# The quantised feed-forward layer rebuilt: weights quantised in the norm block on ACT and POOL, sixteen rows in one stretch, the last subtraction and cast of a row on ACT

## The chip, the cores and the metric

The kernel runs on one core of one Trainium2 chip. The metric is device time in microseconds (us) of one launch; the time before is the median of three runs. Engines are called as in the profile: PE (TensorE), PEld (its weight loads), DVE (VectorE), ACT (ScalarE), POOL (GpSimd), SP (SyncE, which issues the DMAs here).

## The reference

A stack of four attention and four feed-forward layers on x of 16 batch elements x 128 tokens x 256 features, each added to x with a gate. The layer that the change rewrites is the first feed-forward layer, with activations quantised to 8 bits and weights to -1, 0, 1:

```python
def act_quant(x):
    scale = 127.0 / jnp.clip(jnp.max(jnp.abs(x), axis=-1, keepdims=True), EPS)
    return jnp.clip(jnp.round(x * scale), -128.0, 127.0) / scale
def weight_quant(w):
    scale = 1.0 / jnp.clip(jnp.mean(jnp.abs(w)), EPS)
    return jnp.clip(jnp.round(w * scale), -1.0, 1.0) / scale
def bitlinear(x, w):
    return jnp.einsum('bsd,hd->bsh', act_quant(x), weight_quant(w))
# x + tanh(g_ffn[0]) * bitlinear(silu(bitlinear(n, w1)) * bitlinear(n, w3), w2),  n = layernorm(x), hidden width 704
```

The attention before it (32 heads of 8 features, with rotary positions) is touched in the order of its work.

## The kernel before

X stays in SBUF as [128 tokens, 16 batch elements, 256]. The program is a list of blocks; each block gives every engine its own instruction stream, and engines meet only at semaphores and at the end of a block.

The quantised layer was two entries of the list. `norm_block(2, "quant")` normalises the 16 rows on DVE (L358), takes each token's largest magnitude (L382), scales and rounds by adding MAGIC = 1.5 x 2^23 (L388), clips (L392), subtracts MAGIC again (L393), PE turns the rows (L416) and ACT copies them as bf16 to XQT (L426). SP loads the weights of a later layer meanwhile. `quant_block` then works on its own weights, which came with an earlier prefetch: DVE sums magnitudes in three parts (L2244), PE adds over partitions (L2178), DVE forms mean and step, scales and rounds (L2254), clips (L2258), and writes bf16 WB (L2261). Only then does the row loop begin. It is a hardware loop of four turns with four rows each (a row is one batch element). POOL copies the turn's inputs to XS (L2172). For a row:

- PE: gate and up products (L2188), 8 matmuls into three PSUM banks chosen by the row's parity; the products of row b+1 are ahead of the turning of row b
- ACT: SG = silu(gate x scale) (L2230)
- DVE: H = up x scale x SG (L2266), largest magnitude (L2273), six small operations (L2274 to L2280), scale and round to Y (L2282), clip (L2283), subtract and cast to HQ (L2286)
- PE turns HQ (L2196), ACT copies to HT (L2225), PE projects down (L2203), DVE adds to X (L2291), one row late.

In `small_attention` each engine walks the same table of stages per batch element. NS = 8 slots make a period; OFF gives the slot of each stage and ORDER the sequence of the stages that share a slot. With kind "rope", `turn_av` and `attended` stand in slots 2 and 3, `score` in every even slot. On DVE `attended` (L1039, L1047) divides the turned values (PE, L814) by their sums, and `score` takes two maxima of score banks (L997).

`Chain` counts instructions of an engine on a semaphore: `step` counts one, `settle` waits for all counted, `link` is both.

## Time and profile before

| | us |
|---|---|
| median of 3 runs (lowest, highest) | 2657.47 (2652.13, 2659.86) |
| the profiled execution, its own time | 2646.94 |
| its span, first to last instruction | 2645.2 |
| mean granted TensorE clock | 0.923 of full |
| PE busy / DVE / ACT / POOL | 2303.1 / 1648.5 / 1109.7 / 693.7 |

The profile comes from one execution. A row of the timeline is one instruction, or several of one line merged, with its start from the span's beginning, its duration, and in brackets how long the engine stood idle before it and what released it. L numbers are lines of the kernel before. A merged row's duration covers the instructions from the first's start to the last's end.

### The profile page before, as it was taken

What the parts mean: (1) busy time and instruction counts of PE and PEld (TensorE: products, weight loads), DVE (VectorE), ACT (ScalarE), POOL (GpSimd) and SP (SyncE); (2) the same over time, 40 slices, a digit from 0 to 9 for tenths busy, and PEclk for the clock granted to TensorE, in tenths of its full rate; (3) what the DMA queues carried; (4) which work ended last, traced back from release to release, by engine and by line L of the source; (5) the groups of instructions that cost most, each with busy time, mean ns of one, the idle gap of its engine ahead of it and who ended that gap; (6) DMA issues with size and microseconds to landing.
All of it is one profiled execution on the core that took longest, in us unless ns stands there. A gap on an engine that the chain in (4) does not pass through costs nothing. (4 is left out here: it accounts for less than half of the span.)

```text
span 2645.2 us, 46716 instructions
## 1 busy us (share of the span) xinstructions
PE 2303.1 (87%) x16030; PEld 1853.8 (70%) x16031; DVE 1648.5 (62%) x3846; ACT 1109.7 (42%) x2327; POOL 693.7 (26%) x622
## 2 busy tenths in 40 slices
PE   5999835699999499989789999969949996989998
PEld 3666523599999377768779989958837775846667
DVE  5677576666667644456768878856756774522227
ACT  2555513344444155522367777742215662111221
POOL 2000000133232100022345555532145432510014
PEclk7999966799999699999999999989969996989999
DMA  2000030200000100000100000000000004121112
GB/s 84 6 6 4 6 121 0 106 5 9 8 5 1 64 1 1 1 6 1 67 30 5 10 5 1 1 34 1 1 4 6 6 3 168 74 98 46 46 42 82
DMA packets 36585, 77.11 MB, mean 29 GB/s; under 512 B 8801, under 2 KB 29921, under 8 KB 33330
## 3 DMA queue, kind: packets, MB, share of 16 engines
q1 hardware_dynamic: 33330, 66.36, 7.0%
q0 software_dynamic: 3072, 8.39, 0.9%
q8 instruction: 105, 1.72, 0.3%
q14 instruction: 78, 0.64, 0.1%
HBM read 58.22 MB, written 16.52 MB: 28 GB/s over the span
## 5 line engine op out<-in xcount | busy, mean ns | idle before, releaser
L997 DVE TENSOR_REDUCE nmax<-PS 128x4 f32<-128x512 f32 (+1 forms) x320 | 169.1, 578 | 172.4 <-PE PS L746 166.9
L1119 ACT ACTIVATE pT<-PS 128x512 f32<-128x512 f32 x256 | 150.0, 600 | 42.1 <-PE PS L769 40.9
L233 POOL TENSOR_TENSOR LNR<-LNV,MHALF 128x4 f32<-128x4 f32 (+4 forms) x48 | 41.4, 862 | 446.6 <-DVE LNV L227 445.6
L2644 PE MATMUL PS<-EXP_routed,XT_routed 128*128 x312 | 143.3, 603 | 2.3 <-DVE XT_routed L2721 2.3
L2032 ACT ACTIVATE H<-PS 128x512 f32<-128x512 f32 x64 | 38.2, 597 | 231.1 <-PE PS L1963 231.1
L416 PE MATMUL PS<-IDENT,xn 128*128 128x128 f32 x224 | 46.2, 396 | 92.4 <-DVE xn L358 48.8
L790 PE MATMUL PS<-pT,vs 128*32 128x128 f32 (+1 forms) x2048 | 123.9, 286 | 0.5 <-ACT avT L1129 0.4
L1251 POOL TENSOR_TENSOR WREG<-WREG,STAT 128x512 f32<-128x512 f32 x64 | 66.6, 1040 | 217.6 <-DVE STAT L1371 217.6
L614 POOL TENSOR_TENSOR hrstd<-hvar,MHALF 128x16 f32<-128x16 f32 x32 | 92.5, 2908 | 109.5 <-DVE hvar L961 109.5
L1101 ACT CAST qT<-PS 128x512 fp32r<-128x512 f32 x96 | 56.2, 586 | 153.2 <-PE PS L705 153.0
L1963 PE MATMUL PS<-XHI,WHI 128*128 128x512 f32 x256 | 102.3, 400 | 12.1 <-POOL WLO L2041 11.7
L416 PEld LDWEIGHTS PS<-IDENT,xn 128*128 128x128 f32 x224 | 42.8, 214 | 95.3 <-DVE xn L358 51.1
L2086 DVE TENSOR_TENSOR H<-H,PS 128x512 f32<-128x512 f32 x64 | 44.0, 687 | 98.7 <-ACT H L2032 98.2
L2727 DVE TENSOR_TENSOR H_routed<-H_routed,PS 128x512 f32<-128x512 f32 x39 | 26.8, 687 | 124.1 <-PE PS L2644 124.1
L1454 ACT CAST PHI<-PS 128x512 fp32r<-128x512 f32 x64 | 37.6, 587 | 158.5 <-PE PS L1328 158.5
L2644 PEld LDWEIGHTS PS<-EXP_routed,XT_routed 128*128 128x128 f32 x312 | 60.1, 194 | 62.6 <-issue 60.8
L1376 DVE TENSOR_REDUCE STAT<-PS 128x4 f32<-128x512 f32 x64 | 44.0, 687 | 93.3 <-PE PS L1317 93.1
L1963 PE MATMUL PS<-XHI,WLO 128*128 128x512 f32 x256 | 101.8, 398 | 0.0
L1963 PE MATMUL PS<-XLO,WHI 128*128 128x512 f32 x256 | 101.1, 395 | 0.0
L746 PEld LDWEIGHTS PS<-kT,qT 24*128 24x128 f32 (+1 forms) x1024 | 69.9, 194 | 38.3 <-issue 35.2
L1587 POOL TENSOR_TENSOR STAT<-STAT,MHALF 128x4 f32<-128x4 f32 x64 | 64.5, 1007 | 106.5 <-DVE STAT L1718 106.5
L1841 ACT ACTIVATE WREG<-PS,STAT 128x128 f32<-128x128 f32 x256 | 90.8, 374 | 2.5 <-DVE STAT L1751 2.5
(400 smaller groups left out, 7537.3 us busy)
## 6 DMA issues: line engine op xcount, KB each, us to landing
EXP_routed<-experts SPq DMA_DIRECT2D x8, 1536.0 KB, 11.5
WREG<-weights SPq DMA_DIRECT2D x4, 1536.0 KB, 8.1
rows_in<-ZERO SPq DMA_DIRECT2D x1, 4992.0 KB, 16.2
XG_routed<-rows_in SPq DMA_DIRECT2D x39, 128.0 KB, 2.0
rows_out<-Y_routed SPq DMA_DIRECT2D x39, 128.0 KB, 1.7
WREG<-weights SPq DMA_DIRECT2D x2, 2129.0 KB, 10.8
WREG<-weights SPq DMA_DIRECT2D x2, 2048.5 KB, 9.5
WREG<-wo SPq DMA_DIRECT2D x2, 2048.0 KB, 7.6
```

What stands on the lines that cost most here:

```text
L416: ins = pe.transpose(PS[2 * (g % 2) + k][:, b * P:(b + 1) * P], XN[:, g * GROUP + b, k * P:(k + 1) * P], IDENT[:, :])
L614: pool.tensor_tensor(hrstd[:, n, :], hvar[:, n, :], MHALF[:, 0:NH], ALU.pow).then_inc(rstd_out.sem, 1)
L746: ins = pe.matmul(PS[n % 2][:, c * P:(c + 1) * P], qT[rows, r, 4 * half + c, :], kT[rows, r, 4 * half + c, :], start=not causal, stop=True ...
L790: ins = pe.matmul(dst, v1[:, r, h, :], pT[:, u % PB, c * P:(c + 1) * P], start=True, stop=True, skip_group_check=True)
L997: ins = dve.tensor_reduce(dst, S[:, :, lo:hi], AX, ALU.max, negate=True)
L1101: act.copy(dst, PS[5][:, :]).then_inc(qkT_sb.sem, 1)
L1119: act.activation(pT[:, u % PB, :], PS[2 + u % 2][:, :], ACT.Exp, scale=float(HD) ** -0.5).then_inc(p_exp.sem, 1)
L1251: pool.tensor_tensor(pr, pr, psums[:, t % 2, :].unsqueeze(2).broadcast_to([P, 4, P]), ALU.mult).then_inc(p_norm.sem, 1)
L1587: pool.tensor_tensor(qrstd[:, t % 2, :], qvar[:, t % 2, :], MHALF[:, 0:4], ALU.pow).then_inc(rstd_out.sem, 1)
L1841: ins = act.activation(PR[:, t % 2, cols], PS[0][:, cols], ACT.Exp, bias=nmax[:, t % 2, c:c + 1], accum_out=psums[:, t % 2, c:c + 1])
L1963: ins = pe.matmul(bank[:, :], gate_or_up(wt, a, which, k, f), xt[:, t % 2, k, :], start=(k == 0 and m == 0 and not (mod and which == 0)), ...
L2644: ins = pe.matmul(bank[:, :], XT[:, c % 3, k, :], EXP[:, bass.ds(off + (which * GU + k * UH), UH)], start=(k == 0), stop=(k == KD - 1))
```

## The change

- `quant_layer` joins the two blocks: they share an area of SBUF, so that WB and HQ exist during the norm block.
- In the norm block ACT takes the three parts' magnitudes with sums (into WB as scratch), PE adds them up, DVE forms mean and step ahead of its maxima, ACT scales and rounds the parts in place, POOL clips them, ACT subtracts MAGIC and writes WB; POOL clears HQ first. The subtraction on the activations (L393) moves into ACT's copy after the turn.
- The row loop is one stretch of 16 rows without a hardware loop and without the copies on POOL; two rows' products are ahead of the first turning. Scales cg and cu are formed once for all rows.
- On DVE a row has three small operations instead of six, Y is double-buffered, and the last subtraction with the cast to HQ goes to ACT as an activation with a bias.
- In the rope attention `attended` stands ahead of `score` in ORDER.
- MOD_END goes from 8 to 7, as the list has one entry less. SHIFT holds the two bias constants.

```diff
+                    ch.step(pool.memset(SHIFT[:, 0:1], MAGIC))
+                    ch.step(pool.memset(SHIFT[:, 1:2], -MAGIC))
...
+            if quant:
+                begin(1, w_abs=1, w_mean=1, w_step=1, w_round=3, w_clip=3)
+                qs, WB, HQ, wsum, wmean, wstep = mine
+                parts = [(w(qs, n)[:, :], WB[:, lo:hi]) for n, lo, hi in QPARTS]
...
+                        dve.wait_ge(w_mean.sem, w_mean.at(0, 1))
+                        ch.link(dve.tensor_scalar(wmean, PS[7][:, 0:3], 1.0 / (HID0 * DIM), 1e-5, ALU.mult, ALU.max))
+                        dve.reciprocal(wstep, wmean).then_inc(w_step.sem, 1)
...
-                            ch.link(dve.tensor_scalar(part, part, MAGIC + 127.0, MAGIC - 128.0, ALU.min, ALU.max))
-                            dve.tensor_scalar(part, part, MAGIC, None, ALU.subtract).then_inc(xn_ready.sem, 1)
+                            dve.tensor_scalar(part, part, MAGIC + 127.0, MAGIC - 128.0, ALU.min, ALU.max).then_inc(xn_ready.sem, 1)
...
+                elif quant:
+                    @block.gpsimd
+                    def _(pool):
+                        pool.memset(HQ[:, :, :], 0.0)
+                        for n, (raw, _) in enumerate(parts):
+                            pool.wait_ge(w_round.sem, w_round.at(0, n + 1))
+                            pool.tensor_scalar(raw, raw, MAGIC + 1.0, MAGIC - 1.0, ALU.min, ALU.max).then_inc(w_clip.sem, 1)
...
+                    if quant:
+                        pe.wait_ge(w_abs.sem, w_abs.at(0, 1))
+                        pe.matmul(PS[7][:, 0:3], ONES[:, :], wsum, start=True, stop=True).then_inc(w_mean.sem, 1)
...
-                    dst = XQT if quant else XNT
+                    if quant:
+                        act.wait_ge(w_loaded[qs].sem, 32)
+                        for n, (raw, whole) in enumerate(parts):
+                            ins = act.activation(whole, raw, ACT.Abs, accum_out=wsum[:, n:n + 1])
+                        ins.then_inc(w_abs.sem, 1)
+                        act.wait_ge(w_step.sem, w_step.at(0, 1))
+                        for n, (raw, _) in enumerate(parts):
+                            act.activation(raw, raw, ACT.Identity, scale=wstep[:, n:n + 1], bias=SHIFT[:, 0:1]).then_inc(w_round.sem, 1)
+                        for n, (raw, whole) in enumerate(parts):
+                            act.wait_ge(w_clip.sem, w_clip.at(0, n + 1))
+                            act.activation(whole, raw, ACT.Identity, bias=SHIFT[:, 1:2])
...
-                            act.copy(dst[:, k, g * GT:(g + 1) * GT], PS[2 * (g % 2) + k][:, :]).then_inc(xnT_sb.sem, 1)
+                            src, mine_ = PS[2 * (g % 2) + k][:, :], slice(g * GT, (g + 1) * GT)
+                            if quant:
+                                act.activation(XQT[:, k, mine_], src, ACT.Identity, bias=SHIFT[:, 1:2]).then_inc(xnT_sb.sem, 1)
+                            else:
+                                act.copy(XNT[:, k, mine_], src).then_inc(xnT_sb.sem, 1)
...
-                    ORDER = ("turn_max", "score", "score_t", "av", "turn_av", "attended", "copy_x", "add", "pad_max", "turn", "heads",
+                    ORDER = ("turn_max", "attended", "score", "score_t", "av", "turn_av", "copy_x", "add", "pad_max", "turn", "heads",
...
-        def quant_block(s, tg):
-            begin(TURNS, dve_step=STEPS, act_step=STEPS, copied=1, gu_ps=GROUP, silu_done=GROUP, h_done=GROUP,
-                  o_tok=GROUP, pT_ps=GROUP, pT_sb=GROUP, down_ps=GROUP, x_done=GROUP, rstd_in=1)
-            begin(1, s_ps=1, s_sub=1, gained=1, p_exp=1)
+        QPARTS = (("w1", 0, KD * HID0), ("w3", KD * HID0, 2 * KD * HID0), ("w2", 2 * KD * HID0, WIDTH[1]))
+        def quant_layer(s, tg, prefetch):
+            WB = tile("WB", [P, WIDTH[s]], BF16)
+            HQ = tile("HQ", [P, 2, HID0P], BF16)
+            wsum, wmean, wstep = STAT[:, 0:3], STAT[:, 4:7], STAT[:, 8:11]
+            norm_block(prefetch, "quant", mine=(s, WB, HQ, wsum, wmean, wstep))
+            quant_block(tg, WB, HQ, wmean)
+        def quant_block(tg, WB, HQ, wmean):
+            begin(1, dve_step=STEPS, act_step=STEPS, gu_ps=BATCH, silu_done=BATCH, h_done=BATCH,
+                  o_tok=BATCH, pT_ps=BATCH, pT_sb=BATCH, down_ps=BATCH, x_done=BATCH, rstd_in=1, p_exp=1, h_clip=BATCH)
...
-            WB = tile("WB", [P, WIDTH[s]], BF16)
-            XS = tile("XS", [P, KD, GT])
...
-            XSB = XS[:, 0, :].bitcast(BF16).rearrange("p (k t) -> p k t", k=KD)
...
-            H, Y = tile("H", [P, HID0])[:, :], tile("Y", [P, HID0])[:, :]
-            HQ, HT = tile("HQ", [P, 2, HID0P], BF16), tile("HT", [P, 2, HID0P], BF16)
+            H, Y = tile("H", [P, HID0])[:, :], tile("Y", [P, 2, HID0])
+            HT = tile("HT", [P, 2, HID0P], BF16)
+            cg, cu = tile("cg", [P, BATCH]), tile("cu", [P, BATCH])
...
+            wgain = STAT[:, 12:13]
...
+                    def gate_up(b):
...
+                            pe.wait_ge(h_done.sem, h_done.at(0, b - 1))
...
+                                    ins = pe.matmul(hidden_bank(b, n, c), XQT[:, k, tok], m[:, k, lo:hi],
...
+                    def turn_hidden(b):
+                        pe.wait_ge(o_tok.sem, o_tok.at(0, b + 1))
+                        if b:
+                            pe.wait_ge(pT_sb.sem, pT_sb.at(0, b))
...
+                    def project_down(b):
+                        pe.wait_ge(pT_sb.sem, pT_sb.at(0, b + 1))
+                        if b:
+                            pe.wait_ge(x_done.sem, x_done.at(0, b))
...
+                    gate_up(0)
+                    gate_up(1)
+                    for b in range(BATCH):
+                        if b + 2 < BATCH:
+                            gate_up(b + 2)
+                        turn_hidden(b)
+                        project_down(b)
...
+                    act.wait_ge(rstd_in.sem, rstd_in.at(0, 1))
+                    ch = Chain(act, act_step)
...
+                    def hidden_out(b):
+                        act.wait_ge(h_clip.sem, h_clip.at(0, b + 1))
+                        if b >= 2:
+                            act.wait_ge(pT_ps.sem, pT_ps.at(0, b - 1))
+                        act.activation(HQ[:, b % 2, 0:HID0], Y[:, b % 2, :], ACT.Identity, bias=SHIFT[:, 1:2]).then_inc(o_tok.sem, 1)
+                        act.wait_ge(pT_ps.sem, pT_ps.at(0, b + 1))
+                        if b >= 2:
+                            act.wait_ge(down_ps.sem, down_ps.at(0, b - 1))
+                        act.copy(HT[:, b % 2, :], PSB[6][:, 0:HID0P]).then_inc(pT_sb.sem, 1)
...
+                    for b in range(BATCH):
+                        act.wait_ge(gu_ps.sem, gu_ps.at(0, b + 1))
+                        for c, (lo, hi) in enumerate(halves):
+                            ins = act.activation(SG[:, b % 2, lo:hi], hidden_bank(b, 0, c), ACT.Silu, scale=cg[:, b:b + 1])
+                            if c == 0:
+                                ch.step(ins)
+                        ins.then_inc(silu_done.sem, 1)
+                        if b:
+                            hidden_out(b - 1)
+                    hidden_out(BATCH - 1)
+                    ch.close()
...
+                    ch = Chain(dve, dve_step)
+                    ch.step(dve.tensor_scalar(cu[:, :], AQ[:, :], wmean[:, 1:2], None, ALU.mult))
+                    ch.step(dve.tensor_scalar(wgain, wmean[:, 2:3], TG[:, tg:tg + 1], None, ALU.mult))
+                    dve.tensor_scalar(cg[:, :], AQ[:, :], wmean[:, 0:1], None, ALU.mult).then_inc(rstd_in.sem, 1)
...
+                    def hidden(b):
+                        dve.wait_ge(silu_done.sem, silu_done.at(0, b + 1))
...
+                        dve.wait_ge(h_done.sem, h_done.at(0, b + 1))
...
+                        ch.link(dve.tensor_scalar(hmax, hmax, 1e-5, 1.0 / 127.0, ALU.max, ALU.mult))
+                        ch.step(dve.tensor_scalar(hout[:, b % 2:b % 2 + 1], hmax, wgain, None, ALU.mult))
+                        ch.link(dve.reciprocal(hinv, hmax))
+                        y = Y[:, b % 2, :]
...
+                            dve.wait_ge(o_tok.sem, o_tok.at(0, b - 1))
+                        ch.link(dve.tensor_scalar(y, H, hinv, MAGIC, ALU.mult, ALU.add))
+                        dve.tensor_scalar(y, y, MAGIC + 127.0, MAGIC - 128.0, ALU.min, ALU.max).then_inc(h_clip.sem, 1)
...
+                    def add_out(b):
+                        dve.wait_ge(down_ps.sem, down_ps.at(0, b + 1))
+                        dve.scalar_tensor_tensor(out=X[:, b, :], in0=PS[7][:, 0:DIM], scalar=hout[:, b % 2:b % 2 + 1], in1=X[:, b, :],
...
+                    for b in range(BATCH):
+                        hidden(b)
+                        if b:
+                            add_out(b - 1)
+                    add_out(BATCH - 1)
+                    ch.close()
...
-        MOD_END = 8
+        MOD_END = 7
...
-            lambda: norm_block(2, "quant"),
-            lambda: quant_block(1, 4),
+            lambda: quant_layer(1, 4, 2),
```

Of the old row loop only the new lines are shown; what they replace is described above and stands in the code.

## Rows read from the trace of the kernel before

**Rows 1.** Busy time by stretch, 328 to 498 us; columns: stretch, length, each engine, clock, DMA.

```profile
328.00:353.00 25.00, 6.52 (x32) 6.28 (x32) 20.37 (x46) 4.58 (x8) 0.61 (x2) 0.54 0.32 126
...
367.00:395.00 28.00, 15.65 (x79) 8.96 (x80) 18.93 (x47) 8.36 (x13) 1.41 (x1) 0.68 0.05 15
```

**Rows 2.** Timeline, norm block and start of quant block: start us, us, engine, line, work, idle.

```profile
328.71 5.26 DVE L358 TENSOR_SCALAR xn<-X,LNM,LNR 128x256 f32<-128x256 f32 x16 [0.90 <-PEq L479]
...
334.01 4.42 DVE L382 TENSOR_REDUCE aux<-xn 128x16 f32<-128x4096 f32 x1
...
344.29 0.69 DVE L393 TENSOR_SCALAR xn<-xn 128x1024 f32<-128x1024 f32 x1
...
345.04 6.52 PE L416 MATMUL PS<-IDENT,xn 128*128 128x128 f32 x32 [18.68 <-DVE xn L393]
...
352.55 4.81 DVE L2244 TENSOR_REDUCE STAT<-WREG 128x1 f32<-128x1408 f32 x3 [3.57 <-PEq L338]
...
366.96 4.68 PE L2188 MATMUL PS<-WB,XS 128*128 128x512 bf16 x16 [8.96 <-DVE WB L2261]
```

**Rows 3.** Timeline, the first inner row and the end of the last row.

```profile
370.56 1.07 DVE L2266 SCALAR_TENSOR_TENSOR H<-PS,STAT,SG 128x512 f32<-128x512 f32 x2 [3.56 <-ACT SG L2230]
...
372.66 0.15 DVE L2274 TENSOR_SCALAR STAT<-STAT 128x1 f32<-128x1 f32 x1
...
373.47 0.59 DVE L2282 TENSOR_SCALAR Y<-H,STAT 128x704 f32<-128x704 f32 x1
...
374.65 0.53 DVE L2286 TENSOR_SCALAR HQ<-Y 128x704 bf16<-128x704 f32 x1
...
375.09 1.07 DVE L2266 SCALAR_TENSOR_TENSOR H<-PS,STAT,SG 128x512 f32<-128x512 f32 x2
...
375.31 0.82 PE L2196 MATMUL PS<-IDENTB,HQ 128*128 128x128 bf16 x6 [3.67 <-DVE HQ L2286]
...
376.17 0.80 ACT L2225 COPY HT<-PS 128x768 bf16<-128x768 bf16 x1 [3.49 <-PE PS L2196]
...
377.10 1.46 PE L2203 MATMUL PS<-WB,HT 128*128 128x256 bf16 x6 [0.96 <-ACT HT L2225]
...
480.23 0.48 DVE L2291 SCALAR_TENSOR_TENSOR X<-PS,STAT,X 128x256 f32 x1 [3.05 <-PE PS L2203]
```

**Rows 4.** Timeline, TensorE in the first group of four rows.

```profile
378.35 2.55 PE L2188 MATMUL PS<-WB,XS 128*128 128x512 bf16 x8
...
383.42 1.36 PE L2188 MATMUL PS<-WB,XS 128*128 128x512 bf16 x8
```

**Rows 5.** TensorE busy and granted clock, a stretch of a later stage.

```profile
1342.00:1344.00 2.00, 1.41 (x9) 1.00 0.00 0
```

**Rows 6.** Timeline, a copy on POOL beside a two-constant operation on DVE.

```profile
384.95 1.41 POOL L2172 COPY XS<-XNT 128x1024 bf16 x1 [31.15 <-PE PS L2188]
...
385.50 1.24 DVE L2283 TENSOR_SCALAR Y<-Y 128x704 f32<-128x704 f32 x1
```

**Rows 7.** Groups by line and shape, POOL then ACT: busy us, mean ns.

```profile
L598 POOL TENSOR_SCALAR WREG<-WREG,TG 128x256 f32<-128x256 f32 x2 | 2.0, 976 | 0.0
...
L593 POOL MEMSET vs<- 128x3072 f32 x2 | 5.3, 2657 | 0.0
...
L2005 ACT CAST WHI<-WREG 128x1536 fp32r<-128x1536 f32 x8 | 11.8, 1470 | 0.6 <-PEq L479 0.3 <-PEq L338 0.3
...
L1841 ACT ACTIVATION_READ_ACCUMULATOR WREG<-PS,STAT 128x1 f32 x256 | 54.4, 213 | 0.0
...
L2230 ACT ACT_TABLE_LOAD x4 | 5.1, 1283 | 23.4 <-DVE STAT L2297 23.4
```

**Rows 8.** Timeline in the first attention, DVE then PE; wait of line 814's matmuls.

```profile
288.69 1.29 DVE L997 TENSOR_REDUCE nmax<-PS 128x4 f32<-128x512 f32 x2
...
290.62 0.63 PE L814 MATMUL PS<-IDENT,avT 128*128 128x128 f32 x4 [0.99 <-DVE otok L1047]
...
  DVE otok L1047: 14.7, 14
```

More of the change, by code:

```diff
@@ L134, in build @@
         quant_step = count("quant_step")
+        h_clip = count("h_clip")
+        w_abs, w_mean, w_step, w_round, w_clip = (count(n) for n in ("w_abs", "w_mean", "w_step", "w_round", "w_clip"))
         modb_loaded = count("modb_loaded")
@@ L325, in _, with norm_block @@
                     act.sem_inc(act_step.sem, STEPS - 1)
-        def norm_block(prefetch, kind="plain", tg=None, rows=None, loads=None, stats=False):
+        def norm_block(prefetch, kind="plain", tg=None, rows=None, loads=None, stats=False, mine=None):
             rms, quant = kind == "rms", kind == "quant"
@@ L2205, in project_down @@
                         ins.then_inc(down_ps.sem, 1)
-                    with pe.Fori(0, TURNS) as i:
-                        pe.wait_ge(copied.sem, copied.at(i, 1))
-                        gate_up(i, 0)
-                        for b in range(GROUP):
-                            if b + 1 < GROUP:
-                                gate_up(i, b + 1)
-                            turn_hidden(i, b)
-                            project_down(i, b)
+                    gate_up(0)
+                    gate_up(1)
```

90 lines of the change are left out of this document (3 added, 87 removed).

## The prediction, made before the change ran

> **What bounds the kernel now.** I read the span and the granted clock first, then the busy table by stretch, then the timeline of the quantised feed-forward layer (which the change rewrites) and of the first attention (of which it reorders one entry), then the groups by shape for operations that the layer does not have yet. One core runs everything, so every microsecond by which a stage ends sooner comes off the span, if the next stage does not wait for something else; the layer's next stage only needs X.
>
> The layer lasts from 328.7 us to 480.7 us: norm block to 352.5, weight work on DVE until TensorE's first gate-and-up product at 366.96, then 16 inner rows (one batch element each) until the last addition at 480.23 + 0.48 [rows 2, 3]. The reader is to see three things. In the norm block DVE is busy 20.4 of 25 us while PE, ACT and POOL do little [rows 1]. From 352.55 to 366.96 DVE works alone on weights that landed long before, and PE stands idle [rows 2]. In the row loop no engine is full: in 28 us DVE works 18.9, PE 15.7, ACT 8.4, at a mean clock of 0.68 [rows 1]. Row to row DVE needs 375.09 - 370.56 = 4.53 us plus some 0.4 for the addition (0.48 in its row, a tenth overlapped), so 4.92 [rows 3]. But 113.7 us over 4 turns is 28.4 per turn, and 4 x 4.92 is 19.7: 8.7 us per turn are drain and refill, because the hardware loop ends each group of four rows before the next one starts.
>
> **Part 1, weights and norm together.** The change moves the weights' sums of magnitudes, scaling and final subtraction to ACT, their clipping to POOL, and puts all three into the norm block. On ACT a 128x1536 pass takes 1.47 us and the read of an accumulator 0.213 [rows 7]; three passes of 1408 to 1536 columns with sums are at most 4.9 us. They run from 328.7 to 333.6 beside DVE's 16 normalisations (5.26 us, to 334.0) [rows 2]. Mean, PE's small product and two tiny DVE operations then hold DVE until about 334.8: +0.8 us on the path. ACT scales three parts until 339; POOL starts the first clip near 336.2.
>
> What does a POOL clip cost? The trace has none of this size. The only operation of its kind is 128x256 in 0.976 us; POOL's 3072-column memset runs at 2.657/3072 = 0.86 ns a column [rows 7]. The low bound puts the extra columns at that rate: 0.976 + 1152 x 0.86 ns = 2.0, 2.0 and 2.1 us, 6 in all. The high bound scales the whole 0.976 by columns: 5.4, 5.4, 5.9, 16.6 in all. Nothing excludes either; I take the middle, 11 us.
>
> The clips run beside DVE's work, and that is not free. At 384.95 POOL copied for 1.41 us, and a DVE operation with two constants that started at 385.50 took 1.24 us, ending 0.4 us after the copy; the group's usual time is 0.53 (the removed L2286 of the same size shows it) [rows 3, 6]. So such DVE operations and a POOL instruction exclude each other, whoever started first. The Trainium skill, SBUF — State Buffer, section "Who interferes with whom", says so as a rule: the shared port pair is an exclusive lock for a whole instruction, taken by DVE's tensor_scalar in its two-port mode and never by tensor_reduce. By that rule, the trace agrees; without it the sum below would lose about 6 us less in this part.
>
> DVE's reduction (4.42 us, to 339.2) takes no part in that; what follows does: small operations 0.8, 16 scalings 4.3, four clips at 0.69 [rows 2], about 7.6 us. With 11 us of POOL from 336.2, of which 3 lie under the reduction, the two together end near 336.2 + 11 + 7.6 = 354.8. Behind the last clip ACT still has a subtraction (1.5 us), and ACT's eight copies of the turned rows (4.6 together [rows 1]) are queued behind it: 361 if POOL comes last, 357 if DVE does. I take 359.5, and the first product 0.4 us later, at 360 instead of 366.96: **gain 7**. With cheap clips the path is DVE's own: 334.8 + 4.4 + 0.8 + 4.3 + 0.7 = 345, 1.5 more where a clip bars it, 7.3 for PE's transposes and copies: 354.2, gain 12.7. With dear ones 366.6: gain 0. No DMA moves: the next weights' transfer stays in the norm block and the 5 MB zero-fill at the head of the row block, both on SP's queue, which nothing here waits for. The removed four subtractions (0.69 each) shorten DVE's tail but PE's 6.52 us of transposes hid all but the first [rows 2].
>
> **Part 2, the row loop.** The copies of the inputs on POOL go (they were hidden), the loop is written out over 16 rows, rows are double-buffered, so three of four refills go. On DVE each row loses the last subtraction and cast (0.56 with its wait; 0.53 itself) and three of six small operations. From 372.66 to 373.47 they took 0.81 us [rows 3]; with three left I count 0.47. What stays: 4.53 - 0.56 - 0.34 + 0.39 = **4.02 us a row**. ACT takes over the cast, which I cost like its 768-column copy, 0.80; it then has (8.36 - 1.28)/4 + 0.8 = 2.6 us a row, the 1.28 being the turn's table load; three of its four go with the loop [rows 1, 3, 7]. Is ACT's chain late? From the clip of row b-1: cast 0.8, transposes 0.5 to 0.8, copy 0.8, gate function 1.0 for row b+1 ((8.36 - 1.28)/4 less the 0.8), waits 0.3: 3.4 to 3.7, while DVE has row b to do, 4.02. So DVE sets the pace, with 0.3 to 0.6 us to spare. The double-buffered Y is what allows it: DVE does not wait for the cast of the row before.
>
> TensorE must keep up: gate-and-up, transposes, down product. At the high clock (2.4 GHz) they are 1.36 + about 0.45 + about 0.8 (the low-clock rows times 1.36/2.55) = 2.6 us plus 1 us of waiting for ACT's copy: 3.6, less than 4.02. At the low clock (1.2 GHz) they are 2.55 + 0.82 + 1.46 + 0.96 = 5.8 us and PE would set the pace [rows 3, 4]. Which clock? PE would be busy 2.6/4.02 = 65% at the high one. A later stage with 1.41 of 2 us, 70%, kept 1.0 [rows 5]; before the change the clock rose after about 4 us of nearly unbroken products (the 2.55 us group at 378.35, the 1.36 us one at 383.42 [rows 4]); the 0.68 of a whole turn has its idle ends in it [rows 1]. The first three gate-and-up products now stand back to back, so it should rise in the first rows, and stay.
>
> Sum: 3.6 us to the first H (370.56 - 366.96), 16 x 4.02 = 64.3, and a tail of 3.6 (cast, transposes, copy, down product, addition; the last 0.4 of DVE's period is in it): 71.5 instead of 113.7, **gain 42**. Bounds: 70 if the small operations hide entirely, 96 if the clock stays low (16 x 5.8 + 3.6). The checks: 3 refills x 8.7 and 16 x 0.9 are 40.5.
>
> **Part 3, the order in the first attention.** DVE now serves the attended values ahead of two score reductions. At 288.69 two reductions took 1.29 us, and PE's second turn of the values waited 0.99 for what followed them; 14 such waits are 14.7 us [rows 8]. After the change that wait goes, but the reductions come 0.6 us later (they ended at 289.98, PE went on at 290.62) and PE's next scores wait for them some 0.45. **Gain** 14 x 0.5 = **7**. Bounds: all of it, 14; or a loss of 8, if the reductions' 0.6 us delay lands on PE every time and nothing is given back, since a wait for PE now stands ahead of two reductions in DVE's queue.
>
> **Together.** 7 + 42 + 7 = 56 us. The profiled execution took 2646.94 us (span 2645.2), so 2591 on its own terms. The median shown is 2657.5, 0.4% above it, so 2601 as a median.
>
> **The rivals.** (a) The clock stays low in the row loop, or falls again and again: PE paces, 96 us, total gain 32: 2625. For it: the turn's mean was 0.68 [rows 1], and 65% is below the 70% that I have seen hold. Against: each gap in a row would be 1 us or less. 20%.
> (b) Clips cheap and the wait in the attention wholly gone: gain 12.7 + 43 + 12, 2590. 12%.
> (c) ACT's table: if the plain bias function and the gate function did not share a table, each row would load twice, 2 x 1.28 us, ACT would need 5.2 us of work and 0.7 of waiting a row: 5.9 x 16, gain about 32, 2626. Copies and the gate function alternate now on one load a turn [rows 7]; the bias form is not in the trace. 5%. The Trainium skill, ScalarE: Activation LUTs, section "Table sets: the hidden batching unit", says identity and abs are in every set, which speaks against this rival; no run here shows it yet.
> (d) Slower than before: POOL's clips are far dearer than any row. They are ahead of ACT's subtraction and so of the first product. The 49 us won elsewhere plus the 11 us assumed are used up when the three take 67 us, 22 each, four times the high bound; at 25 us each it ends at 2667. 1%.
> (e) The layer does what it says, but the attention loses 8: 2616, inside the likeliest's range.
>
> **Numbers.** Likeliest (DVE paces rows at the high clock, clips between bounds): 60%, 2601, own range 2588 to 2616. Others and mixtures share the rest. 8 in 10 between 2585 and 2628. A measurement here tells 0.3% (8 us) from no change: faster 0.97, same 0.02, slower 0.01.
>
> **What the new profile would show.** First product of the layer 24 to 33 us after its first normalisation; POOL clips of 2 to 6 us; DVE's scalings stretched by them; H to H in the loop 4.0 us and no break every fourth row; clock near 1.0; one table load; PE's wait for otok gone and a shorter one for nmax in its place. Wrong it would be with an H-to-H of 5.7, with clips over 6 us, or with a first attention that is no shorter.

## The result, and the profile after

The changed kernel took 2574.89 us (median of 4 runs, 2574.58 to 2576.07); the kernel before took 2654.80 in the same comparison (4 runs, 2651.11 to 2659.86). The ratio is 0.9699 (95% interval 0.9679 to 0.9718). The prediction was 2601, its range 2585 to 2628: the sign was right, the gain too small. The profiled execution after took 2575.12 us (span 2573.4, clock 0.937), so the gain profile to profile is 71.8 us, where the sum of steps gave 56.

The first step in the new trace is to cut it where the old one was cut, at the first instructions of the stages:

| stage | before, us | after, us | difference | forecast |
|---|---|---|---|---|
| start to the first normalisation of the layer | 328.7 | 305.7 | -23.0 | -7 |
| from there to the first gate-and-up product | 38.3 | 25.2 | -13.1 | -7 |
| from there to the end of the row loop | 114.0 | 74.2 | -39.8 | -42 |
| all later stages | 2164.2 | 2168.3 | +4.1 | 0 |

Part 2 came as forecast, part 1 twice as large, part 3 three times. The last row was not foreseen and is not explained: one stage whose code the change does not touch took 438.6 us before and 444.6 after. In the fourteen profiles of this document it took 438.6 to 440.8 in the four kernels with the old quantised layer and 442.7 to 444.8 in the ten with the new one, so it goes with that layer; its lost clock went from 5.1 to 8.5 us, which is 3.4 of the 6. ("Lost clock" is the sum over a stretch of (1 - granted clock) x time, read in steps of 2 us. Where the first attention is given as a stage below, it is counted from its block's start, 4.1 us behind the span's start: 324.6 us before and 301.6 after.)

The timeline of the norm block after, which answers to [rows 2]:

```profile
305.72 1.38 POOL L415 MEMSET HQ<- 128x1536 bf16 x1 [0.29 <-POOLq L514]
305.74 1.38 ACT L446 ACTIVATE WB<-WREG 128x1408 bf16<-128x1408 f32 x1 [3.51 <-PEq L514]
305.76 6.32 DVE L367 TENSOR_SCALAR xn<-X,LNM,LNR 128x256 f32<-128x256 f32 x16 [0.90 <-PEq L514]
...
312.27 4.39 DVE L394 TENSOR_REDUCE aux<-xn 128x16 f32<-128x4096 f32 x1
312.39 4.57 ACT L450 ACTIVATE WREG<-WREG,SHIFT,STAT 128x1408 f32<-128x1408 f32 x3 [2.36 <-DVE STAT L392]
314.05 2.80 POOL L418 TENSOR_SCALAR WREG<-WREG 128x1408 f32<-128x1408 f32 x2 [6.95 <-ACT WREG L450]
...
316.87 4.28 ACT L453 ACTIVATE WB<-WREG,SHIFT 128x1408 bf16<-128x1408 f32 x3
...
317.04 1.47 POOL L418 TENSOR_SCALAR WREG<-WREG 128x1536 f32<-128x1536 f32 x1 [0.20 <-ACT WREG L450]
317.28 1.27 DVE L398 TENSOR_SCALAR rinv<-rinv 128x16 f32<-128x16 f32 x1
318.58 4.29 DVE L400 TENSOR_SCALAR xn<-xn,rinv 128x256 f32<-128x256 f32 x16
322.90 2.50 DVE L404 TENSOR_SCALAR xn<-xn 128x1024 f32<-128x1024 f32 x4
323.65 5.82 PE L437 MATMUL PS<-IDENT,xn 128*128 128x128 f32 x32 [12.98 <-DVE xn L404]
...
330.93 2.55 PE L2216 MATMUL PS<-WB,XNT 128*128 128x512 bf16 x16 [1.46 <-PEq L347]
...
332.37 1.28 ACT L2263 ACT_TABLE_LOAD   x1 [1.75 <-PE PS L2216]
```

Read DVE alone: it has no idle of note, and PE's idle before its turns (12.98) was ended by DVE. So DVE's own chain, with PE's transposes and ACT's copies behind it, sets the first product. The three clips on POOL take 2.80 + 1.47 us, two of them lie under the maxima, and they are over at 318.5, ahead of the scalings. What is left of the exclusion between POOL and DVE is two rows: the small operation of line 398 takes 1.27 (its neighbours take 0.17) and ends with the clip, and the 16 normalisations take 6.32 instead of 5.26 [rows 2] beside POOL's clear.

The timeline of one inner row in the middle of the loop, which answers to [rows 3, 4]:

```profile
355.69 1.07 DVE L2282 SCALAR_TENSOR_TENSOR H<-PS,cu,SG 128x512 f32<-128x512 f32 x2
...
358.91 0.53 DVE L2297 TENSOR_SCALAR Y<-Y 128x704 f32<-128x704 f32 x1
359.35 0.48 DVE L2301 SCALAR_TENSOR_TENSOR X<-PS,STAT,X 128x256 f32<-128x256 f32 x1
359.47 0.88 ACT L2254 ACTIVATE HQ<-Y,SHIFT 128x704 bf16<-128x704 f32 x1 [0.88 <-DVE Y L2297]
359.74 1.07 DVE L2282 SCALAR_TENSOR_TENSOR H<-PS,cu,SG 128x512 f32<-128x512 f32 x2
360.41 0.51 PE L2225 MATMUL PS<-IDENTB,HQ 128*128 128x128 bf16 x6 [0.64 <-ACT HQ L2254]
...
360.95 0.80 ACT L2258 COPY HT<-PS 128x768 bf16<-128x768 bf16 x1 [0.60 <-PE PS L2225]
361.65 1.00 ACT L2263 ACTIVATE SG<-PS,cg 128x512 f32<-128x512 f32 x2
361.81 0.83 PE L2233 MATMUL PS<-WB,HT 128*128 128x256 bf16 x6 [0.89 <-ACT HT L2258]
...
362.34 0.59 DVE L2296 TENSOR_SCALAR Y<-H,STAT 128x704 f32<-128x704 f32 x1
362.47 1.36 PE L2216 MATMUL PS<-WB,XNT 128*128 128x512 bf16 x8
```

H to H is 359.74 - 355.69 = 4.05 us, DVE never waits in it, PE and ACT each wait for the other in every row. The busy table shows the clock beside it, in the steady rows (columns as in [rows 1]):

```profile
331.00:346.00 15.00, 8.93 (x50) 5.11 (x49) 10.49 (x27) 7.18 (x11) 0.00 (x0) 0.77 0.98 328
346.00:396.00 50.00, 31.02 (x246) 19.69 (x246) 46.54 (x111) 32.03 (x51) 0.00 (x0) 1.00 0.01 5
```

The waits of PE in the first attention, which answer to [rows 8] (us in all, times, longest):

```profile
PE PS L757 <- ACT kT L1136: 3.8, 13, 0.3
...
PE PS L781 <- DVE nmax L1032: 2.1, 3, 1.4
PE PS L849 <- DVE otok L1082: 1.1, 2, 0.8
```

The 14.7 us in 14 waits for the attended values are down to 1.1 in 2. The waits for the score maxima have grown in their place by 0.7 us only: 2.1 in 3, where the trace before has this row:

```profile
PE PS L746 <- DVE nmax L997: 1.4, 1, 1.4
```

That gives 12.9 us net. The other 10 lie in TensorE's clock. Before, TensorE's timeline around one such wait, and the busy table of three stretches (length, TensorE busy, clock, DMA):

```profile
221.47 1.08 PE L814 MATMUL PS<-IDENT,avT 128*128 128x128 f32 x4 [1.07 <-DVE otok L1047]
...
222.35 1.91 PE L661 MATMUL PS<-WREG,xs 128*128 128x256 f32 x4
```

```profile
84.00:88.00 4.00, 3.74 (x14) 0.57 0.01 4
...
168.00:172.00 4.00, 2.94 (x23) 0.74 0.02 4
220.00:225.00 5.00, 3.93 (x24) 0.66 0.00 0
```

The same matmuls after, where line 849 does not wait, and the same stretches:

```profile
205.01 0.64 PE L849 MATMUL PS<-IDENT,avT 128*128 128x128 f32 x4
...
205.49 1.03 PE L696 MATMUL PS<-WREG,xs 128*128 128x256 f32 x4
...
206.36 0.59 PE L675 MATMUL PS<-WREG,cs 128*128 128x256 f32 x2
```

```profile
84.00:88.00 4.00, 4.00 (x55) 1.00 0.08 18
...
168.00:172.00 4.00, 3.76 (x53) 1.00 0.02 4
220.00:225.00 5.00, 4.92 (x58) 1.00 0.05 13
```

Before, the matmuls that follow some of the 1 us waits run at the lower level (1.91 us for what takes 1.03 at the higher), five times in this stage, some 3.4 us each; after, none between 70 us and its end. The clock record of the trace before puts the five falls at 84.6, 118.7, 169.9, 221.1 and 272.3 us, each inside a wait for otok or at most 0.3 us behind its end. Lost clock of the stage: 29.5 us before, 18.8 after. Of these 10.7 the five stretches are 8.5; the rest lies mostly in the low clock at the stage's start, which lasted to 70.9 us before and to 68.6 after. The sum 12.9 + 10.7 is 23.6 for a stage that became 23.0 shorter.

### The profile page after: what moved, and what is told of

Its sections match the earlier page's. It is cut to its first block and busy times, and to the rows that moved or that the text cites. A ratio compares the mean times of both kernels' runs of the same rounds, so it can differ in the third digit from the quotient of the medians.

```text
span 2573.4 us, 46464 instructions
## 1 busy us (share of the span) xinstructions
PE 2278.9 (89%) x16030; PEld 1840.7 (72%) x16031; DVE 1619.2 (63%) x3780; ACT 1133.9 (44%) x2352; POOL 693.1 (27%) x624
## 5 line engine op out<-in xcount | busy, mean ns | idle before, releaser
L2067 ACT ACTIVATE H<-PS 128x512 f32<-128x512 f32 x64 | 38.3, 599 | 231.0 <-PE PS L1998 231.0
L1286 POOL TENSOR_TENSOR WREG<-WREG,STAT 128x512 f32<-128x512 f32 x64 | 66.6, 1040 | 218.1 <-DVE STAT L1406 218.1
L1489 ACT CAST PHI<-PS 128x512 fp32r<-128x512 f32 x64 | 37.6, 587 | 158.5 <-PE PS L1363 158.5
L1631 POOL TENSOR_TENSOR WREG<-WREG,STAT 128x512 f32<-128x512 f32 x64 | 66.6, 1040 | 95.3 <-DVE STAT L1780 95.2
```

What stands on the lines that cost most here:

```text
L1286: pool.tensor_tensor(pr, pr, psums[:, t % 2, :].unsqueeze(2).broadcast_to([P, 4, P]), ALU.mult).then_inc(p_norm.sem, 1)
L1631: pool.tensor_tensor(pr, pr, psums[:, t % 2, :].unsqueeze(2).broadcast_to([P, 4, P]), ALU.mult).then_inc(p_norm.sem, 1)
```

## The experiments

Kernels of one group ran on one chip beside the kernel before.

**Where the gain of the attention comes from.** The kernel before had medians of 2662.74 us here (15 runs, 2648.42 to 2672.15).

*The new order alone*, in the kernel before:

```diff
-ORDER = ("turn_max", "score", "score_t", "av", "turn_av", "attended", ...
+ORDER = ("turn_max", "attended", "score", "score_t", "av", "turn_av", ...
```

> The kernel before with one edit alone: attended ahead of score in the first attention's ORDER. Theory (waits and clock): TensorE's 14 waits of about 1 us for otok go, and so do the five stretches of 2 to 4 us at the low clock that stood behind such waits; the first attention ends 21 to 24 us sooner, so a ratio near 0.991. Rival (waits alone): 13 to 15 us, the five low stretches stay. Rival (my forecast): 7 us, with a new wait of TensorE for nmax in its place.

Measured: 2627.62 us (2625.36 to 2633.29), ratio 0.9874 (0.9849 to 0.9898). The stage takes 301.1 us in its profile, lost clock 18.9. One line of order is worth 23.5 us in its own stage: most of what the prediction missed in this part. The whole profiled execution fell by 18.3 us, from 2646.94 to 2628.66, as the later stages were 5 longer; the medians lie 35 apart, because the one profile of before was a fast execution. The runs' own clocks say so: the 15 executions of before go from 2648 us at a mean clock of 0.924 to 2672 at 0.911. Their median has 0.917, or 20 us more lost clock than the fastest.

*The old order*, in the changed kernel:

```diff
-ORDER = ("turn_max", "attended", "score", "score_t", "av", "turn_av", ...
+ORDER = ("turn_max", "score", "score_t", "av", "turn_av", "attended", ...
```

> The changed kernel with the old ORDER in the first attention. If the parts add up, it is 21 to 24 us slower than the changed kernel, about 2598 us, with the low-clock stretches back in the first attention. If the attention's gain hung on something else in the change it stays near 2575.

Measured: 2619.37 us (2600.46 to 2621.34), ratio 0.9819 (0.9787 to 0.9852). The attention's gain hangs on the order, but the time is 21 us above the 2598 expected. The stage takes 341.8 us with 48.1 us of lost clock, in the same order in which the kernel before showed 324.6 and 29.5. The waits for otok hardly differ (14.7 us in 14 in the whole stage, as before); the clock does. It has four isolated low stretches as the kernel before has five, and then one long one, which begins at 285 us, again inside a wait for otok (284.3 to 285.3), and lasts to the stage's end at 345.9. Its first 36 us (length, all engines but TensorE left out, clock, DMA):

```profile
284.00:320.00 36.00, 35.00 (x251) 0.52 0.00 1
```

TensorE is busy 35 of 36 us in it, at half speed. The long stretch holds about 30 of the 48.1 us of lost clock, more than the whole excess of 17 us over the stage before. Why this fall lasted and the others did not is not shown.

*Another way to close the gap*: in the kernel before, PE projects ahead of turning the values, so that DVE's answer has time; DVE's order stays.

```diff
-"av", "turn_av", "attended", ..., "out", "project", "value"
+"av", "project", "turn_av", "attended", ..., "out", "value"
```

> The kernel before with another order on TensorE: the projection of a later row stands ahead of the turning of the values, so TensorE works through the 1.5 us in which DVE takes the maxima, and DVE's order is as before. Theory (it is TensorE's gap that costs): same gain as with attended moved, 18 to 24 us, and no low-clock stretches. Rival (what helps is that DVE serves attended early): no gain, or under 5 us.

Measured: 2629.52 us (2622.94 to 2642.56), ratio 0.9894 (0.9866 to 0.9923); the stage takes 302.3 us, lost clock 18.8. Waits of 1.8 us in 2 for otok are left, the short low stretches are gone. Two different edits that only share the closed gap give the same stage. What matters is that TensorE does not stand, not that DVE's maxima come later. The runs still spread over 20 us, at clocks from 0.930 to 0.918.

*The gap filled with useless work*: four matmuls of 256 columns into a free bank ahead of each wait for otok.

```diff
+ for c in range(2 * KD):
+     pe.matmul(PS[6][:, 0:DIM], IDENT[:, :], wq[:, c % KD, :], ...)
  pe.wait_ge(o_tok.sem, o_tok.at(b, g))
```

> The kernel before, with four matmuls of 256 columns (about 1 us at the high clock) into a free bank ahead of each wait for otok; their result is overwritten and the outputs are the same. TensorE's gap is filled but nothing comes sooner. Theory (idle gaps bring the clock down): the low-clock stretches of the first attention go, and 5 to 9 us with them. Rival (the clock falls for another reason, or the gap is all there is): no gain, 0 to 3 us slower.

Measured: 2649.21 us (2647.42 to 2651.90, 10 runs), ratio 0.9958 (0.9939 to 0.9976). Nothing comes sooner by it, and TensorE has more to do: the four matmuls took 1.83 us (202.41 to 204.24 in its timeline), not the 1 us expected, against a gap of 1.07, so the stage, with 328.7 us, is 4 longer than in the profile of before. Yet lost clock is 20.5 instead of 29.5, the five short low stretches are gone, the spread of the runs falls from 24 us to 4.5, and the median from 2662.7 to 2649.2. This separates the two halves of the gain: the clock's half is there without a wait being won. It also ties a part of the spread of the kernel before to the gaps, as its executions now show clocks of 0.928 to 0.932 instead of 0.911 to 0.924. It can't be the whole reason: with the gap closed by the projection the spread was 20 us, with the new order alone 8.

**Parts 1 and 2, one edit each in the changed kernel.** The kernel before: 2657.32 us (7 runs, 2646.12 to 2666.22). The first attention varied in these profiles (below), so the stages are read, from their own starts.

*The weights quantised on DVE at the head of the row block*, as before the change:

```diff
-act.activation(whole, raw, ACT.Abs, accum_out=...)          # and both Identity passes
-pool.tensor_scalar(raw, raw, MAGIC + 1.0, MAGIC - 1.0, ...)
+dve.tensor_reduce(STAT[:, n:n + 1], WREG[1][:, lo:hi], AX, ALU.add, ...)
+dve.tensor_scalar(m, m, wstep[:, n:n + 1], MAGIC, ALU.mult, ALU.add)    # clip and cast follow
```

> The changed kernel with the weights' quantisation taken back to DVE at the head of the row block; all else as changed. Theory (the norm block hides it, and the clips on POOL are cheap): the first product of the layer comes 37 to 39 us after the first normalisation instead of 25.2, the kernel 12 to 14 us slower than the changed one, near 2588. Rival (my forecast's middle): 7 us.

Measured: 2593.02 us (2588.90 to 2599.93), ratio 0.9756 (0.9714 to 0.9798). The first product comes 349.45 - 311.8 = 37.6 us after the first normalisation instead of 25.2: part 1 is worth 12.4 us in the trace. Profile to profile the kernel is 21.5 us slower than the changed one; 6 of the rest are the first attention, 307.7 us in this profile, and 2.5 the later stages.

*POOL clips each part three times*:

```diff
 pool.tensor_scalar(raw, raw, MAGIC + 1.0, MAGIC - 1.0, ALU.min, ALU.max)
+pool.tensor_scalar(raw, raw, MAGIC + 1.0, MAGIC - 1.0, ALU.min, ALU.max)
+pool.tensor_scalar(raw, raw, MAGIC + 1.0, MAGIC - 1.0, ALU.min, ALU.max)
```

> The changed kernel with each of the three clips on POOL done three times over (the same values). That is six more instructions of 1.4 to 1.5 us, 8.6 us on POOL, from 314 to about 327. Theory (a POOL instruction and DVE's two-constant operations shut each other out): DVE's scalings and clips of the activations are pushed back by 4 to 9 us and the copies on ACT wait as well, first product 6 to 10 us later. Rival (no such lock; only ACT's last subtraction is late): the clips end near 327, the last subtraction near 329, the copies behind it near 334: 3 to 4 us later and DVE's operations keep their 0.27 us pace.

Measured: 2593.11 us (2583.99 to 2593.88), ratio 0.9758 (0.9721 to 0.9795). Norm block to first product: 32.1 us instead of 25.2. Its timeline:

```profile
316.45 1.06 DVE L399 TENSOR_SCALAR rinv<-rinv 128x16 f32<-128x16 f32 x1
...
317.54 11.68 DVE L401 TENSOR_SCALAR xn<-xn,rinv 128x256 f32<-128x256 f32 x16
317.56 1.36 POOL L419 TENSOR_SCALAR WREG<-WREG 128x1408 f32<-128x1408 f32 x1
```

The 16 scalings take 11.68 us instead of 4.29, a longer DVE chain by 7.4, while nothing on DVE was edited. A scaling gets in only between two clips. This is what the prediction expected of clips as dear as it assumed; there the mechanism was right, and the changed kernel escapes it because its clips are short. The Trainium skill, SBUF — State Buffer, section "Who interferes with whom", has the port pair held for a whole instruction; the trace agrees, with 11.68 against 4.29.

*Subtraction and cast back on DVE*:

```diff
-act.activation(HQ[:, b % 2, 0:HID0], Y[:, b % 2, :], ACT.Identity, bias=SHIFT[:, 1:2])
+dve.tensor_scalar(HQ[:, b % 2, 0:HID0], y, MAGIC, None, ALU.subtract)
```

> The changed kernel with the last subtraction and cast of a row back on DVE. Theory (DVE paces the rows): H to H goes from 4.06 to 4.6 us, the row block from 74.2 to 82 to 83 us, 8 to 9 us slower than the changed kernel. Rival (ACT's chain paces them): no change, as DVE's 0.56 us replaces ACT's 0.88.

Measured: 2595.20 us (2593.07 to 2596.62), ratio 0.9764 (0.9726 to 0.9801). H to H is 380.95 - 376.33 = 4.62 us instead of 4.05, the row block 81.1 instead of 74.2. The cast is worth 7 us as a stage, where 8 to 9 were expected; the first attention took 311.5 us in this profile, which is 10 of the 21 us between the two profiles. In this row loop the clock did not stay up: after its first rows it fell four more times for some 3.4 us, between 364 and 409 us, and the lost clock is 14.8 us instead of 7.7. It cost nothing, as DVE sets the pace at 4.62 us a row throughout.

*The 16 rows in four groups that drain*, with the order on ACT and DVE to match, everything else as changed:

```diff
+if b and b % GROUP == 0:
+    pe.wait_ge(x_done.sem, x_done.at(0, b))
```

> The changed kernel with the rows in four groups that drain before the next begins, as the hardware loop did; operations and durations are the same. Theory (refills are two thirds of the loop's gain): the three drains add 6 to 9 us each, and the clock falls at them, so the row block goes from 74.2 to 95 to 105 us. Rival (the shorter DVE row is the gain): under 8 us more.

Measured: 2604.05 us (2598.42 to 2610.53), ratio 0.9791 (0.9752 to 0.9831). The row block takes 98.4 us, 24.2 more, or 8 for each of three drains (from one H at 358.73 to the next at 370.81 are 12.1 us instead of 4.05), with a lost clock of 27.4 instead of 7.3. The prediction had 8.7 for each. So of the 40 us of part 2 some 24 are the drains, clock included, and the cast is 7 of the other 16. The remaining 9 (three small operations a row, a second row's products ahead, the copies on POOL gone) were not tested one by one.

**What was left open, and a try at more.** The kernel before: 2657.48 us (11 runs, 2646.65 to 2671.17).

*One Y instead of two*:

```diff
-y = Y[:, b % 2, :];  if b >= 2: dve.wait_ge(o_tok.sem, o_tok.at(0, b - 1))
+y = Y[:, 0, :];      if b >= 1: dve.wait_ge(o_tok.sem, o_tok.at(0, b))
```

> The changed kernel with one Y tile instead of two: VectorE's scaling of a row now waits for ScalarE's cast of the row before it, not of the one two back; nothing else differs. The prediction's sentence, that the double-buffered Y is what allows VectorE's own period: each row would wait about 1 us, the distance from H to H rises from 4.06 to about 5, the row block is some 15 us longer and the time about 2590. The rival, read from the changed kernel's trace: the cast of a row (0.88 us) ends about 2 us before the next row's scaling begins, because the addition, two products into H, the maximum and four small instructions stand between; nothing waits, H to H stays 4.06 and the time stays within its spread of about 2575.

Measured: 2575.39 us (2575.22 to 2582.72), ratio 0.9695 (0.9661 to 0.9729), row block 73.8 us, H to H 4.06. The second Y does nothing: ACT's cast is over about 2 us before the next row is scaled (360.35 against 362.34 in the timeline above). The prediction's sentence on it was wrong, though no number hung on it.

*Forms of POOL's operation*, on a scratch tile in the first block, one after the other:

```diff
+pool.tensor_scalar(probe, probe, 1.0, -1.0, ALU.min, ALU.max)       # line 285
+pool.tensor_scalar(probe, probe, 1.0, None, ALU.min)                # line 286
+pool.tensor_scalar(probe, probe, ONES[:, 0:1], None, ALU.mult)      # line 287
```

> The changed kernel with seven further GpSimd instructions in its first block, on a scratch tile and with nothing waiting for them but their own chain: one clear, then for 256 and for 1408 columns a TENSOR_SCALAR with two immediates, with one immediate, and with one factor read from a tile. The question is which row should have priced the clips. Theory: an immediate form takes about 1 ns a column with two operations as with one (0.3 to 0.4 us for 256, 1.4 for 1408), and the form with a factor from a tile is dearer: 0.98 us for 256, and about 2.1 for 1408 if the factor is a fixed cost, about 5.4 if it is a cost per column. Rival: the row of 0.98 us for 256 columns is mostly a fixed cost of any GpSimd TENSOR_SCALAR; then the immediate forms also take 0.9 or more for 256 columns, and 1408 takes 1.4 because the rate is far below 1 ns a column. The time of the whole kernel is not the question.

The timeline of POOL:

```profile
9.72 0.40 POOL L285 TENSOR_SCALAR probe<-probe 128x256 f32<-128x256 f32 x1
10.21 0.86 POOL L286 TENSOR_SCALAR probe<-probe 128x256 f32<-128x256 f32 x1
11.17 0.94 POOL L287 TENSOR_SCALAR probe<-probe,ONES 128x256 f32<-128x256 f32 x1
12.19 1.36 POOL L285 TENSOR_SCALAR probe<-probe 128x1408 f32<-128x1408 f32 x1
13.63 3.76 POOL L286 TENSOR_SCALAR probe<-probe 128x1408 f32<-128x1408 f32 x1
17.49 3.84 POOL L287 TENSOR_SCALAR probe<-probe,ONES 128x1408 f32<-128x1408 f32 x1
```

The clip's form takes 0.19 us and (1.36 - 0.40)/1152 = 0.83 ns a column. The form of the row that the prediction used takes 0.2 to 0.3 us and 2.5 ns a column: three times as dear per column. Both theories missed one thing, that a factor from a tile is not what costs: the form with one immediate and one operation is as slow (3.76). Two operations are faster than one; why, the runs do not say. (This kernel's one time, 2598.88 us, has 12.4 us of these in it.) The Trainium skill, GPSIMD Engine Reference, section "Performance versus the Vector engine", gives 1.03 cycles an element for short bodies at 1.2 GHz, by which 1408 columns are an estimate of 1.2 us; the clip agrees (1.36), the one-immediate form does not (3.76).

*A version that might be faster still*: POOL clears only the pad columns of HQ, and ACT's table for Silu is called up in the norm block.

```diff
-pool.memset(HQ[:, :, :], 0.0)
+pool.memset(HQ[:, :, HID0:HID0P], 0.0)
+act.activation(STAT[:, 64:65], SHIFT[:, 0:1], ACT.Silu)
```

> The changed kernel, with GpSimd clearing only the 64 pad columns of the two HQ rows instead of all of both (the rest is written by the cast before it is read), and with a one-column Silu on ScalarE at the end of the weight work, ahead of the norm block's evictions, so that the table load lies before the row loop. Theory: the 16 normalisations take 5.26 us instead of 6.32 (the clear no longer bars VectorE), and the first activation of the row loop starts 1.28 us sooner; together about 2 us of 2575, and no second table load between, since the evictions use functions of every table. Rival: the table changes back for the evictions and again for the row loop, two more loads of 1.28 us, and nothing or a loss of about 1 us results. A difference of 2 us is near what the comparison can tell; the profile's stage lengths decide.

Measured: 2582.59 us (2574.71 to 2585.47), ratio 0.9707 (0.9672 to 0.9743). Both effects are there: the normalisations take 5.25 us instead of 6.32, the table load stands at 328.76 under DVE's scalings, the two stages take 23.9 + 73.1 us instead of 25.2 + 74.2. But these 2.4 us do not reach the time: the first attention takes 310.3 us in this profile, and even the fastest run, 2574.71, is not below the changed kernel's 2574.58. It is not shown to be faster than the changed kernel.

*The same, with the clips on DVE*:

```diff
-pool.tensor_scalar(raw, raw, MAGIC + 1.0, MAGIC - 1.0, ALU.min, ALU.max)
+dve.tensor_scalar(raw, raw, MAGIC + 1.0, MAGIC - 1.0, ALU.min, ALU.max)   # ahead of the scalings
```

> The kernel of the run before this one (pads alone, table early), with the three clips of the weights taken from GpSimd and put on VectorE, ahead of its 16 row scalings. Question: is a clip on GpSimd free. Price on VectorE: 4352 columns at 0.56 ns (the rate of its own clip of 1408 columns), about 2.5 us, on the chain that sets the block's end. Price on GpSimd: the barred VectorE instruction of 1.27 us in place of 0.17. Theory: the block is 2.5 - 1.1 = 1.4 us longer than in the run before this one, nothing measurable in the time. Rival: two-operation clips of GpSimd cost VectorE nothing but that one instruction and the shorter chain of the weights ends sooner without helping, so the same 1.4; only if the block becomes shorter was the offload a mistake.

Measured: 2582.03 us (2575.34 to 2584.14), ratio 0.9708 (0.9674 to 0.9742). The three clips take 2.56 us on DVE, line 398 takes its 0.18 again, and the stage is 25.0 us instead of 23.9: having POOL do the clips is worth 1.1 us, not 2.56.

**What stays open.** With the new order the isolated low stretches are gone in all ten profiles that have it. But one long stretch of about 20 us stands in six of them, beginning at 282 to 286 us (at 296 in the kernel with the probes, which runs 12 us late), in a seventh the low clock of the stage's start lasts to 94 us instead of 67 to 71, and three have neither, the changed kernel's among them. In the kernel with one Y, the busy table around its beginning (columns as in [rows 1]):

```profile
266.00:270.00 4.00, 4.00 (x58) 3.01 (x58) 1.71 (x5) 2.08 (x5) 0.00 (x0) 1.00 0.02 4
...
278.00:282.00 4.00, 3.66 (x52) 2.70 (x48) 3.02 (x8) 1.67 (x3) 0.00 (x0) 0.98 0.00 0
282.00:286.00 4.00, 4.00 (x31) 2.50 (x30) 1.76 (x3) 2.06 (x4) 0.00 (x0) 0.50 0.00 0
```

In the 16 us before the fall, two of whose rows are left out, TensorE was busy 15.3 us, with no wait over 0.4 us, so gaps of 1 us do not explain this one. It makes the stage 6 to 11 us longer (307.7 to 312.3 against about 301); that would account for runs of one kernel at 2575 and at 2583, as with one Y, where the clocks of the runs go the same way (0.936 to 0.940 at 2575, 0.937 at 2580, 0.933 at 2583), but only profiled executions show where the time is lost. Nothing here settles what starts it.

## Why the prediction was wrong

**The step that failed is part 3**, "the reductions come 0.6 us later and PE's next scores wait for them some 0.45. Gain 14 x 0.5 = 7". Two things were wrong in it. First, the wait was priced from one period, at 290 us, near the end of the stage, where PE's turning is followed at once by scores. In the other periods the projection stands between (1.03 + 0.59 us at 205.49 and 206.36 above), and the delayed maxima are ready when the scores come. Only in the last two full periods, where it does not, did the forecast wait appear, with 0.39 us at 267.91 and 0.34 at 282.48, near the 0.45 of the text:

```profile
267.91 0.66 PE L781 MATMUL PS<-kT,qT 24*128 24x128 f32 x8 [0.39 <-DVE nmax L1032]
```

So of the 13.6 us of waiting that went only 0.7 came back: 12.9 gained, near the upper bound of 14 that the text named. Second, the bound itself was too low: it counted waits and no clock. The row of the wait was there, and the same view shows the matmuls behind some of these waits at 1.91 us instead of 1.03; the prediction looked at the clock in the row loop only. The filled gap shows the clock's share apart from the waits (9 us of lost clock), the new order alone shows the whole 23.5 us instead of 7. The Trainium skill, TensorE: Matmul & The Clock Gate, section "A second HAM failure mode: psum-queue depth-cycling", describes brief idles between matmul groups that make the clock go up and down; the isolated stretches of before agree, the long one at 282 us does not.

**Part 1: the mechanism held, a term was mis-sized.** The clips were put at 11 us, between 6 and 16.6; they took 4.27. Even the low bound was too high, as it kept the 0.976 us of a 256-column row as a base and added the rest at the memset's rate; that row is of a form that runs at 2.5 ns a column, and the clip's at 0.83. With clips that cheap the text's own case, a first product after 25.5 us and a gain of 12.7, was right: 25.2 and 13.1. The clips tripled (12.7 us) brought the stage to 32.1, where the text had 31.3 for 11 us: its model of the two engines was good, its input was not. For an operation of the row's own form the middle was not far off: by the rows of the three forms, three passes of 1408, 1408 and 1536 columns would take an estimated 11.8 us. The tail's sum has a slip of 0.3 us: 0.8 + 4.3 + 4 x 0.69 is 7.9, not 7.6. The clear of HQ, 1.38 us on POOL and 1.06 on DVE, had been given no price.

**Part 2 came out close, though two of its readings were wrong**: the sentence on the second Y, and the split of the old time into rows of 4.92 us and refills of 8.7. In the first turn before, the H of the four rows start at 370.56, 375.09, 381.97 and 387.61, and the next turn's first at 399.12. So the second step took 6.9 us, as DVE waited 1.87 for a gate function behind products at the low clock (2.55 us, [rows 4]); the third took 5.6, as POOL's copy held the clip up (1.24 instead of 0.53, [rows 6]), so these copies were not quite hidden; and the step across the turn took 11.5, which is 6.6 above the 4.92:

```profile
381.97 1.07 DVE L2266 SCALAR_TENSOR_TENSOR H<-PS,STAT,SG 128x512 f32<-128x512 f32 x2 [1.87 <-ACT SG L2230]
```

The prediction's check "3 refills x 8.7 and 16 x 0.9" comes near the gain all the same, because within a turn the two errors cancel; the forecast itself was added up from the new rows and holds without it. There the steps came true: 4.05 us a row against 4.02, one refill instead of four, a clock of 1.00 from 346 to 396, one table load, DVE not waiting in the steady rows; the gain 39.8 against 42. The cast took 0.88 instead of 0.80, off the path. The clock took another course than forecast: it was already high at the first product (from 328 us), fell once more from 338 to 345, where rows came 4.7 and 4.5 us apart, and fell again at 396, behind the last gate-and-up products. The 2.7 us between 71.5 and 74.2 are 0.2 to the first H, 1.4 over the 15 steps from H to H, 0.8 in the tail and 0.3 until the next block. Rivals (a), (c) and (d), a low clock, tables that change in every row and dear clips, did not occur. Rival (b), cheap clips and a wait wholly gone, did, but its 2590 again counted waits alone: with the clock's 10 it would have been 2580. (In rival (d) the 67 us are the whole gain of 56 plus 11; the text adds 49 and 11.)

**The base.** The sum was made against the profiled 2646.94 and then raised to the median. The changed kernel does not vary as the old one does (2574.58 to 2576.07 in its four runs), and so its profile and its median are the same: the 0.4% by which the old median lies above its profile was no factor to carry over. The clocks of the runs and the filled gap say that it was lost clock, at least in part of the kind that the change removed; four runs are few, as the kernel with one Y, no different in its stages' work, went up to 2582.72. That is 10 of the 26 us between forecast and result; the others are 16 in part 3, 6 in part 1, less 2 in part 2 and 4 in the later stages.

## What to carry to other kernels

When a wait of about 1 us stands in TensorE's stream once a period, look at how long the matmuls behind it take in several periods, not in one: if they sometimes take twice as long, the wait costs its length plus clock, and a kernel whose runs spread by 20 us may owe a part of the spread to it. Price an operation by a row of the same form (number of operations, immediates) before the same engine and size, and where an edit delays something, read the stretch in the middle of the stage, where all its work is present. Before a forecast is scaled from a profile to a median, ask whether the change removes what makes them differ.

## What the runs showed of the hardware that was not expected

- POOL's TENSOR_SCALAR with two immediates and two operations takes 0.40 us for 256 columns and 1.36 for 1408; with one operation 0.86 and 3.76, whether the operand is an immediate or comes from a tile (0.94 and 3.84).
- A clear on POOL, which reads nothing, also holds DVE back: 16 normalisations take 6.32 us beside a clear of 1.38 and 5.25 beside one of 0.20.
- TensorE, busy over 90% of a stage with single waits of about 1 us, showed five stretches at the lower clock, each beginning in such a wait or at most 0.3 us behind it; with the waits filled by useless matmuls the stage had none of these, and the whole kernel was 13 us faster in the median.
- A stretch at the lower clock can also begin after 16 us in which TensorE was busy 15.3, and last 20 us at full load. With the old order one began in a wait and lasted 60 us.
- With the cast on DVE the clock fell four times in the steady rows, and it cost nothing, as TensorE did not set the pace: 4.62 us a row, low or high.
